# Edge-type counts and their embedding rows kept 128 rows high, 124 of them zero

## The chip, the cores and the metric

The program runs on one core of one Trainium2 chip. The metric is the device time of one execution in microseconds (us), as the median of several executions. TensorE's clock has two levels, 1.2 and 2.4 GHz; the profile gives the granted clock of a stretch as a share of the higher one.

## What is computed

Two graph networks run one after the other over 3125 nodes of 256 features and 50000 edges. The second has three attention layers, and this case is about the end of each of them. Cut to that part, the reference is:

```python
for l in range(N_LAYERS):                         # 3 layers
    Q, K, V = per head, from hidden               # 4 heads of 64
    attn = softmax(Q[src] . K[tgt])               # heads against heads, per edge
    msg  = attn @ V[tgt] + Eemb[l][edge_type]     # 3 edge types
    m    = segment_sum(msg @ Wo[l].T + bo[l], src)
    hidden = relu(layer_norm(hidden + m) * ln_g[l] + ln_b[l])
```

The sum over the edges of a node is linear in the embedding row of each edge's type. So it is enough to know, for each node, how many edges it has in all and of each type: four counts. Their product with four rows (the bias `bo` and the three embedding rows, each already multiplied by `Wo`) gives the same contribution.

## The kernel before

All phases are written by hand for each engine, with semaphores between them: a preparation that sorts the edges into tiles, the first network, an entry stage, and then three times an edge phase (`edges1`) and a stage that turns the sums into the next hidden state (`middle`, and for the last layer the final stage). The four counts of each node are made once, in the first network's node phase, and stored to a tensor in DRAM, `counts` (`cntd`), of 4 rows and 3328 columns.

Nodes are taken in blocks of 128, 25 of them live, and in 13 pairs of blocks. `output(l, p)` in TensorE's part does the pair `p`: for each block it makes one group of matmuls into one 128x256 piece of PSUM, named `y`:

- line L1821: two transposes of the old hidden state (`old`)
- line L1824: four float32 products, one per head, of the sums `acc1` with `wo`; the profile shows each as two records, so eight of them
- line L1828: the product of the counts `cc` (4 rows, 128 columns) with `eb` (4 rows, 256 columns); two records

`eb` is made in each layer's opening by ScalarE from PSUM (L1015). SyncE's queue loads `old` and `cc` (L598, L600), in four buffers, each as soon as the pair four before it is done. The order on TensorE is: an opening with three outputs, then for each pair the turning of the new hidden state (`turn_block`, L1849), the projections of the next layer (L1693, L1703) or in the last layer the two final layers (L1880, L1889), and `output(l, p + 3)`. VectorE makes the layer norm's statistics from `y` and adds biases, ScalarE applies the norm.

In the preparation GpSimd first writes 37 blank pieces of 1 MB over the edge records in DRAM (L686), clears a part of the tile `big` (L688), waits for the blank writes, and then scatters the edge records (L699); for its first scatter it also waits for VectorE's first record.

Of the kernel before, what the change touches and what calls it, by code (L numbers as in the profile page):

```python
# [23 lines left out]
ACT = mybir.ActivationFunctionType  # L24
AX = mybir.AxisListType

P = 128
NODES, HID, EDGES, ATTR = 3125, 256, 50000, 64
# [3 lines left out]
BLOCKS = 26  # L32
NPAD = BLOCKS * P
NWIN = NPAD // WIN
# [4 lines left out]
RING = 4  # L39
BODY = GT * RING  # L40
NEED = (EDGES + RWIN * (P - 1)) // P
ITERS = -(-NEED // BODY)
# [21 lines left out]
OLD = 4  # L64
# [3 lines left out]
def gnn(nc, a, out):  # L68
    ctx = ExitStack()
    with ctx:  # L70
        def sb(name, shape, dt=F32):
            return ctx.enter_context(nc.sbuf_tensor(name, shape, dt))
# [4 lines left out]
        def sems(name, n):  # L77
            return [sem(f"{name}{i}") for i in range(n)]

        def dram(name, shape, dt=F32):  # L80
            return nc.dram_tensor(name, shape, dt).ap()
# [10 lines left out]
        x1d = dram("x1", (NPAD, HID))  # L92
        based = dram("base", (NPAD, HID))
        hTd = dram("hiddenT", (NPAD, HID))
        cntd = dram("counts", (4, NPAD))


        bigf = sb("big", [P, NWIN0 * SEG])
# [3 lines left out]
        ring = sb("ring", [P, BODY * 2 * HID])  # L102
# [4 lines left out]
        banks = [ctx.enter_context(nc.psum_tensor(f"bank{i}", [P, 512], F32)) for i in range(8)]  # L107

        def at(region, off, *shape, parts=P):
            n = 1  # L110
            for d in shape:
                n *= d
            v = region[0:parts, off:off + n]
            if len(shape) == 2:
                v = v.rearrange("p (a b) -> p a b", a=shape[0])
            elif len(shape) == 3:
                v = v.rearrange("p (a b c) -> p a b c", a=shape[0], b=shape[1])
            return v
# [7 lines left out]
        def events(phase, words):  # L126
            return {w: sem(f"{phase}_{w}") for w in words.split()}
# [10 lines left out]
        def hold(eng):  # L138

            eng.sem_inc(entered, 1)  # L140
# [8 lines left out]
        def pairs(eng, body):  # L149

            body(0)
            with eng.Fori(1, BLOCKS // 2) as i:
                body(i)
# [43 lines left out]
        def rows(t, b, n=P):  # L197
            return t[bass.ds(b * P, n), :]

        def row_of(v):  # L200
# [18 lines left out]
               for i in range(STREAMS)]  # L219
# [22 lines left out]
        blank = at(ring, 0, BODY, REC)  # L242
# [55 lines left out]
        cts = [accr[0:4, 4096 + P * s:4096 + P * (s + 1)] for s in range(2)]  # L298
# [12 lines left out]
        eeT = at(ring, 1024, HEADS, 4, parts=DH)  # L311
        mbq, lng, lnb, fb1 = (ring[:, 1040 + o:1040 + o + n] for o, n in ((0, 4), (4, 2), (6, 2), (8, 2)))
        borow = ring[0:1, 1056:1312]
        eb = ring[0:4, 1312:1568]
        old = [at(ring, 1568 + 512 * s, 2, 2, P) for s in range(OLD)]
        oldf = [at(ring, 1568 + 512 * s, 2, HID) for s in range(OLD)]
        cc = [ring[0:4, 3616 + HID * s:3616 + HID * (s + 1)] for s in range(OLD)]
        mwkv = at(ring, 4640, 2, 512)
        mbkv = ring[:, 5664:6176]
        mt = [ring[:, 6176 + HID * s:6176 + HID * (s + 1)] for s in range(2)]  # L320
# [14 lines left out]
        pr = events("pr", "consts idx weights x x_read var root norm hot hot_free rank_psum pos tile_base base_psum below win_psum "  # L335
                          "blank cleared rec pool vstep rstep")
# [9 lines left out]
        n1_hT, n1_in, n1_out = sems("n1_hT", 2), sems("n1_in", 2), sems("n1_out", 2)  # L346
# [5 lines left out]
        mid = events("mid", "eb_psum eb y vstat var root stat t T hT q_psum q kv_psum kv clear")  # L352
# [297 lines left out]
        def _(pool):  # L650
            steps = Steps(pool, pr["pool"])
# [34 lines left out]
                pool.dma_start(rect[bass.ds(i * (BODY * P), BODY * P), :].rearrange("(p k) f -> p k f", k=BODY),  # L686
                               blank).then_inc(pr["blank"], 16)
            steps(pool.memset(bigf[96:128, BLOCKS * HID:], 0.0))  # L688
            pool.wait_ge(pr["blank"], 16 * ITERS)


            def scatter(m):
# [35 lines left out]
            def store_x1(i):  # L728
                for s in range(2):
                    pool.wait_ge(n1["x1"], i * 2 + (s + 1))  # L730
                    hold(pool)
                    pool.dma_start(rows(x1d, i * 2 + s), newx[s]).then_inc(n1_out[s], 16)
                    pool.wait_ge(n1["aggT"], i * 2 + (s + 1))
                    hold(pool)
                    pool.dma_start(cntd[:, bass.ds((i * 2 + s) * P, P)], cts[s]).then_inc(n1_out[s], 16)
            pairs(pool, store_x1)
            for s in range(2):
                pool.wait_ge(n1_out[s], 32 * HALF)
# [5 lines left out]
            def put_hidden(turn_, b):  # L744
                pool.wait_ge(mid["hT"], turn_ * LIVE + (b + 1))
                hold(pool)
                pool.dma_start(rows(hTd, b), mhTf[b % HTS]).then_inc(m_hT[b % HTS], 16)
# [9 lines left out]
            for b in range(LIVE):  # L757
                pool.wait_ge(en["base"], b + 1)
                pool.dma_start(rows(based, b), ibase[b % 2]).then_inc(en_base[b % 2], 16)
                put_hidden(0, b)  # L760
                ws = slice(b * WPB, (b + 1 if b < LIVE - 1 else BLOCKS) * WPB)
                steps(pool.memset(QW[0:64, ws, 64:128], 0.0))
                steps(pool.memset(QW[64:128, ws, 0:64], 0.0))
                steps(pool.memset(work[:, 64 * ws.start:64 * ws.stop], 0.0))
                if b < RING:
                    steps(pool.memset(mk[b], 0.0))
            pool.sem_inc(mid["clear"], 1)
            for s in range(2):
                pool.wait_ge(en_base[s], 16 * turn(s, 2)[1])
# [42 lines left out]
        def _(act_):  # L812
            sc_ = nc.scalar
# [171 lines left out]
            def root(l, p):  # L985
                n = len(live(p))
                act_.wait_ge(mid["var"], l * PAIRS1 + (p + 1))
                hold(act_)
                sc_.activation(mst[p % OLD][1][:, 6, 0:n], mst[p % OLD][1][:, 3, 0:n], ACT.Sqrt).then_inc(mid["root"], 1)

            def norm(l, b):
                st4 = mst[b // 2 % OLD][1]
                act_.wait_ge(mid["stat"], l * PAIRS1 + (b // 2 + 1))
                if b > 1:
                    act_.wait_ge(mid["T"], l * LIVE + (b - 1))
                hold(act_)
                sc_.activation(mt[b % 2], banks[2 + b // 2 % 4][:, HID * (b % 2):HID * (b % 2 + 1)], ACT.Identity,
                               bias=st4[:, 1, b % 2:b % 2 + 1], scale=st4[:, 0, b % 2:b % 2 + 1]).then_inc(mid["t"], 1)
# [13 lines left out]
            def opening(l):  # L1012
                act_.wait_ge(mid["eb_psum"], l + 1)
                hold(act_)
                sc_.activation(eb, banks[7][0:4, 0:HID], ACT.Copy).then_inc(mid["eb"], 1)  # L1015
                root(l, 0)
                norm(l, 0)
                norm(l, 1)
                root(l, 1)
                act_.wait_ge(layer_loads, (l + 1) * 96)  # L1020
# [7 lines left out]
            def middle(l):  # L1028
                opening(l)
                for b in range(LIVE):  # L1030
                    turned(l, b)
                    following(l, b)

            with act_.Fori(0, LAYERS - 1) as l:
                edges1(l)
                middle(l)
            edges1(LAYERS - 1)
            opening(LAYERS - 1)
            act_.wait_ge(node_loads, 160)

# [925 lines left out]
```

## Time and profile before

| | us |
|---|---|
| median of 3 runs (4726.91 to 4734.45) | 4732.59 |
| the profiled execution's own time | 4733.66 |
| its span, first to last instruction | 4732.0 |
| mean granted clock of TensorE | 0.901 |
| TensorE matmuls busy | 3780.4 |
| VectorE busy | 3282.2 |
| GpSimd busy | 2978.5 |
| ScalarE busy | 1241.1 |

The span is the time from the first to the last instruction. An engine's busy time is an average over stages that have different limits; which engine a stage waits for is read from the chain of work and from the idle times in that stage.

### The profile page before, as it was taken

What the parts mean: (1) busy time and instruction counts of PE and PEld (TensorE: products, weight loads), DVE (VectorE), ACT (ScalarE), POOL (GpSimd) and SP (SyncE); (2) the same over time, 40 slices, a digit from 0 to 9 for tenths busy, and PEclk for the clock granted to TensorE, in tenths of its full rate; (3) what the DMA queues carried; (4) which work ended last, traced back from release to release, by engine and by line L of the source; (5) the groups of instructions that cost most, each with busy time, mean ns of one, the idle gap of its engine ahead of it and who ended that gap; (6) DMA issues with size and microseconds to landing.
All of it is one profiled execution on the core that took longest, in us unless ns stands there. A gap on an engine that the chain in (4) does not pass through costs nothing.

```text
span 4732.0 us, 140096 instructions
## 1 busy us (share of the span) xinstructions
PE 3780.4 (80%) x36172; PEld 2913.8 (62%) x36173; DVE 3282.2 (69%) x9313; ACT 1241.1 (26%) x2644; POOL 2978.5 (63%) x3108
## 2 busy tenths in 40 slices
PE   5344537787777977888888888888888989999988
PEld 3122215555554445777777657777776567777777
DVE  9566635666665543888888637888886468888874
ACT  0111104444443122222222222222222222222223
POOL 4477777777774125777777327777774167777751
PEclk7666668778887989999999999999999999999999
DMA  9433327777852225666662236666631356666312
GB/s 386 116 102 100 100 86 136 143 143 142 141 96 55 63 87 160 168 180 167 166 171 52 64 108 164 176 169 168 172 75 48 103 160 175 171 171 172 97 34 69
DMA packets 625196, 621.89 MB, mean 131 GB/s; under 512 B 430254, under 2 KB 490078, under 8 KB 620352
## 3 DMA queue, kind: packets, MB, share of 16 engines
q0 software_dynamic: 196448, 443.25, 34.0%
q1 hardware_dynamic: 417408, 167.04, 15.5%
q10 hardware_dynamic: 11232, 10.23, 0.6%
q8 instruction: 60, 0.98, 0.1%
q14 instruction: 48, 0.39, 0.0%
HBM read 671.77 MB, written 123.01 MB: 168 GB/s over the span
## 4 chain that ended last, share of the span: by engine, by line
PE 46%; issue 17%; DMA 10%; POOL 10%; DVE 8%; ACT 6%; DVEq 1%; ACTq 1%; POOLq 0%; SPq 0%
PE bank L1774 15%; PE bank L1788 7%; ACT side L980 5%; POOL edge_records L699 5%; PE bank L1770 5%; DMA ring<-dst_rows,work 4%; PE bank L1756 4%; POOL ring L721 4%; PE bank L1693 3%; DVE work L1337 3%; PE bank L1824 3%; DMA work<-edge_records 2%; PE bank L1703 2%; DMA ring<-in_attr 1%; PE bank L1669 1%
## 5 line engine op out<-in xcount | busy, mean ns | idle before, releaser
L784 POOL DMA_INDIRECT ring<-kv_rows,work x1776 | 1771.8, 998 | 592.8 <-issue 455.4
L1774 PE MATMUL bank<-big,side 128*128 x7104 | 1062.4, 283 | 0.0
L1774 PEld LDWEIGHTS bank<-big,side 128*128 128x128 f32 x7104 | 939.2, 193 | 49.2
L721 POOL DMA_INDIRECT ring<-dst_rows,work x592 | 590.8, 998 | 190.6 <-issue 162.8
L1770 PE MATMUL bank<-neg,work 128*128 128x256 bf16 x1776 | 485.3, 273 | 217.9 <-ACT side L980 215.0
L1337 DVE TENSOR_REDUCE work<-bank 128x32 f32<-128x512 f32 x888 | 573.7, 682 | 56.1 <-PE bank L1774 54.8
L1390 DVE TENSOR_TENSOR work<-bank,work 128x1024 f32<-128x1024 f32 x444 | 543.7, 1224 | 15.4
L969 ACT ACTIVATE work<-work 128x64 f32<-128x64 f32 x444 | 113.8, 256 | 1674.8 <-DVE work L1348 1667.4
L1361 DVE TENSOR_TENSOR work<-work,bank 128x64 f32 x1776 | 392.8, 221 | 229.6 <-issue 102.6
L1756 PE MATMUL bank<-ident,ring 128*128 128x128 f32 x3552 | 511.5, 282 | 47.5 <-DMA ring<-kv_rows,work 34.5
L1788 PE MATMUL bank<-work,ring 128*64 128x64 f32 x14208 | 512.9, 225 | 23.6 <-DVE work L1361 12.2
L980 ACT ACTIVATE side<-bank 128x512 f32<-128x512 f32 x888 | 484.1, 595 | 112.1 <-PE bank L1756 61.7
L1788 PEld LDWEIGHTS bank<-work,ring 128*64 128x64 f32 x14208 | 460.6, 138 | 86.0 <-issue 56.0
L1756 PEld LDWEIGHTS bank<-ident,ring 128*128 128x128 f32 x3552 | 381.3, 141 | 103.0 <-issue 36.7
L1609 PE MATMUL bank<-big,work 96*128 x1184 | 385.7, 482 | 59.9 <-issue 27.2
L1770 PEld LDWEIGHTS bank<-neg,work 128*128 128x128 bf16 x1776 | 176.5, 99 | 309.7 <-issue 309.7
L1609 PEld LDWEIGHTS bank<-big,work 96*128 96x128 f32 x1184 | 267.3, 237 | 114.7 <-issue 71.9
L1223 DVE TENSOR_TENSOR big<-big,bank 32x260 f32 x592 | 251.0, 424 | 116.8 <-DVE big L1223 110.2
L1234 DVE TENSOR_TENSOR work<-bank,ring 128x512 f32<-128x512 f32 x296 | 204.6, 692 | 183.5 <-DMA ring<-dst_rows,work 102.1
L699 POOL DMA_INDIRECT edge_records<-side,work x196 | 198.4, 1012 | 138.0 <-issue 121.6
L1530 PE MATMUL bank<-work 128*128 128x208 bf16 x392 | 126.4, 343 | 197.6 <-DVE work L1077 136.9
L699 POOL DMA_INDIRECT edge_records<-ring,work x196 | 201.0, 1025 | 93.1 <-issue 58.8
(244 smaller groups left out, 4646.8 us busy)
## 6 DMA issues: line engine op xcount, KB each, us to landing
edge_records<-ring POOLq DMA_DIRECT2D x37, 1024.0 KB, 40.6
work<-edge_records SPq DMA_DIRECT2D x148, 256.0 KB
ring<-kv_rows,work POOLq DMA_INDIRECT x1776
kv_rows<-side SPq DMA_DIRECT2D x75, 256.0 KB, 2.0
work<-edge_packs SPq DMA_DIRECT2D x444, 40.0 KB
hiddenT<-ring POOLq DMA_DIRECT2D x75, 128.0 KB, 2.0
ring<-dst_rows,work POOLq DMA_INDIRECT x592
big<-big SPq DMA_DIRECT2D x36, 256.0 KB, 3.2
```

What stands on the lines that cost most here:

```text
L699: pool.indirect_dma_start(rect, bass.IndirectOffsetOnAxis(ap=slot[z][:, j:j + 1], axis=0), recc[z][:, j, :], None, bounds_check=all_rows, ...
L721: pool.indirect_dma_start(qg[t], None, qrows, bass.IndirectOffsetOnAxis(ap=rec[g][:, k, R_DST:R_DST + 1].bitcast(I32), axis=0), bounds_che ...
L784: pool.indirect_dma_start(kv[t], None, kvrows, bass.IndirectOffsetOnAxis(ap=index[g][:, k:k + 1].bitcast(I32), axis=0), bounds_check=live_ ...
L980: sc_.activation(kTh[z], banks[z][:, :], ACT.Copy).then_inc(e1["T"], 1)
L1337: v.tensor_reduce(sc[:, 2 * z:2 * z + 2, :], banks[2 + z][:, :].rearrange("p (k c n) -> p k c n", k=2, n=WIN), AX.X, ALU.max).then_inc(e1[ ...
L1361: v.tensor_tensor(sums, sums, sum_bank(g)[:, DH * k:DH * (k + 1)].rearrange("p (h n) -> p h n", n=WIN), ALU.add).then_inc(e1["added"], 1)
L1390: v.tensor_tensor(A[:, :, :, :], att[:, :, :].unsqueeze(3).broadcast_to([P, GT, 16, WIN]), pk[g][:, :, 0:WIN].unsqueeze(2).broadcast_to([P ...
L1609: t = mm(banks[2 + 2 * (g % 2) + z][:, HID * (k % 2):HID * (k % 2 + 1)], lh[g % 2][0:R_OH, P * k:P * (k + 1)], big[0:R_OH, bass.ds(ws[k], ...
L1756: t = nc.tensor.transpose(banks[z][:, HID * k + P * j:HID * k + P * (j + 1)], kv[g * GT + 2 * z + k][:, P * j:P * (j + 1)], ident[:, :])
L1770: mm(banks[2 + z][:, cs:cs + 16 * WIN], mk[g][:, P * k:P * (k + 1)], neg[:, :], start=True, stop=False)
L1774: m = mm(banks[2 + z][:, cs + 8 * WIN * j:cs + 8 * WIN * (j + 1)], kT[k][:, P * j:P * (j + 1)], q, start=False, stop=j == 1)
L1788: m = mm(sum_bank(g)[half:half + DH, DH * k:DH * (k + 1)], kv[g * GT + k][:, HID + DH * j:HID + DH * (j + 1)], A[:, k, HEADS * j:HEADS * ( ...
```

## The change

The counts and their embedding rows are held with 128 rows, of which rows 4 to 127 are zero, so that the product of L1828 is one of 128 rows with 128 rows. The tensor `counts` gets 128 rows; the preparation writes zeros to all of it with four DMAs of 32 rows; the node phase still writes rows 0 to 3. `cc` is loaded with 128 rows. `eb` moves from `ring` to a free strip of `bigf`, is cleared once by GpSimd in the entry stage, and ScalarE still writes its rows 0 to 3.

```diff
-        cntd = dram("counts", (4, NPAD))
+        cntd = dram("counts", (P, NPAD))
...
-        eb = ring[0:4, 1312:1568]
+        eb = bigf[:, NWIN * P + 8:NWIN * P + 8 + HID]
...
-        cc = [ring[0:4, 3616 + HID * s:3616 + HID * (s + 1)] for s in range(OLD)]
+        cc = [ring[:, 3616 + HID * s:3616 + HID * (s + 1)] for s in range(OLD)]
...
             steps(pool.memset(bigf[96:128, BLOCKS * HID:], 0.0))
-            pool.wait_ge(pr["blank"], 16 * ITERS)
+            for z in range(4):
+                pool.dma_start(cntd[32 * z:32 * (z + 1), :], bigf[96:128, BLOCKS * HID:BLOCKS * HID + NPAD]
+                               ).then_inc(pr["blank"], 16)
+            pool.wait_ge(pr["blank"], 16 * ITERS + 64)
...
-                    pool.dma_start(cntd[:, bass.ds((i * 2 + s) * P, P)], cts[s]).then_inc(n1_out[s], 16)
+                    pool.dma_start(cntd[0:4, bass.ds((i * 2 + s) * P, P)], cts[s]).then_inc(n1_out[s], 16)
...
+                if b == RING:
+                    steps(pool.memset(eb, 0.0))
...
-                sc_.activation(eb, banks[7][0:4, 0:HID], ACT.Copy).then_inc(mid["eb"], 1)
+                sc_.activation(eb[0:4, :], banks[7][0:4, 0:HID], ACT.Copy).then_inc(mid["eb"], 1)
```

No other instruction is added or taken away. Line numbers behind the insertions grow by up to five, so L1821, L1824 and L1828 become L1826, L1829 and L1833.

On TensorE, at the start of a layer's outputs, the program before has these rows (each row is an instruction of the program with the shape that it writes; `bank` is PSUM, `ring` holds `wo`, `old`, `cc` and `eb`, `work` holds `acc1`):

```order
1100 L1821 MATMUL bank<-ident,ring 128x128 x2
1101 L1824 MATMUL bank<-ring,work 128x256 x4
1102 L1828 MATMUL bank<-ring 128x256
1103 L1821 MATMUL bank<-ident,ring 128x128 x2
1104 L1824 MATMUL bank<-ring,work 128x256 x4
1105 L1828 MATMUL bank<-ring 128x256
```

and the changed one has these:

```order
1100 L1826 MATMUL bank<-ident,ring 128x128 x2
1101 L1829 MATMUL bank<-ring,work 128x256 x4
1102 L1833 MATMUL bank<-big,ring 128x256
1103 L1826 MATMUL bank<-ident,ring 128x128 x2
1104 L1829 MATMUL bank<-ring,work 128x256 x4
1105 L1833 MATMUL bank<-big,ring 128x256
```

The order and the count are the same; only the operand of the third row comes from another tile, and its height, which these rows do not print, is now 128.

On GpSimd, in the preparation, the rows around the first scatter were (`edge_records` is the tensor of sorted edges):

```order
31 L686 DMA edge_records<-ring 128x2048
32 L685 REGISTER_ALU
33 L685 COMPARE_AND_BRANCH
34 L688 MEMSET big 32x20384
35 L699 DMA edge_records<-side,work 75776x128 x7
```

and become:

```order
31 L686 DMA edge_records<-ring 128x2048
32 L685 REGISTER_ALU
33 L685 COMPARE_AND_BRANCH
34 L688 MEMSET big 32x20384
35 L690 DMA counts<-big 32x3328 x4
36 L702 DMA edge_records<-side,work 75776x128 x7
```

Four writes stand between the memset and the wait that precedes the first scatter, and that wait now includes them.

## Rows read from the trace of the kernel before

**Rows 1.** The page: its span, and busy time and share of TensorE's matmuls.

```profile
span 4732.0 us, 140096 instructions
...
PE 3780.4 (80%) x36172; PEld 2913.8 (62%) x36173; DVE 3282.2 (69%) x9313; ACT 1241.1 (26%) x2644; POOL 2978.5 (63%) x3108
```

**Rows 2.** Chain of work that ended last: shares by engine, by line.

```profile
PE 46%; issue 17%; DMA 10%; POOL 10%; DVE 8%; ACT 6%; DVEq 1%; ACTq 1%; POOLq 0%; SPq 0%
PE bank L1774 15%; PE bank L1788 7%; ACT side L980 5%; POOL edge_records L699 5%; PE bank L1770 5%; DMA ring<-dst_rows,work 4%; PE bank L1756 4%; POOL ring L721 4%; PE bank L1693 3%; DVE work L1337 3%; PE bank L1824 3%; DMA work<-edge_records 2%; PE bank L1703 2%; DMA ring<-in_attr 1%; PE bank L1669 1%
```

**Rows 3.** Stretches with outputs: length, busy by engine, clock, DMA.

```profile
core 0: us, PE busy (x) PEld busy (x) DVE busy (x) ACT busy (x) POOL busy (x), PEclk, DMA share, GB/s
2668.00:2825.00 157.00, 146.48 (x841) 92.71 (x841) 65.84 (x256) 36.88 (x90) 25.63 (x38) 0.99 0.31 96
3635.00:3792.00 157.00, 146.48 (x847) 92.84 (x846) 66.23 (x256) 36.51 (x89) 25.61 (x38) 0.99 0.31 96
4595.00:4710.00 115.00, 113.57 (x595) 87.70 (x595) 46.35 (x231) 44.62 (x124) 10.33 (x19) 0.98 0.21 66
```

**Rows 4.** Chain of work, last layer: start, us, what.

```profile
4627.42 1.06 PE bank L1889 x4
4628.48 0.22 PE bank L1821 x2
4628.70 1.73 PE bank L1824 x8
4630.43 0.62 PE bank L1828 x2
4631.05 0.37 PE bank L1821 x2
```

**Rows 5.** Chain of work, first layer's middle stage.

```profile
2694.14 0.37 PE bank L1821 x2
2694.51 1.73 PE bank L1824 x8
2696.24 0.62 PE bank L1828 x2
2696.86 0.37 PE bank L1821 x2
...
2699.59 0.37 PE bank L1849 x2
...
2701.68 0.22 PE bank L1849 x2
...
2706.57 0.37 PE bank L1821 x2
```

**Rows 6.** Source line L1828: matmuls, ns min/median/max, first and last start.

```profile
L1828 PE MATMUL bank<-ring x150: 374/478/791, 2671.6 to 4707.4; 4*128 4x256 f32 x150
```

**Rows 7.** Weight loads, last layer: start, us, in brackets idle before.

```profile
4647.29 0.36 PEld L1821 LDWEIGHTS bank<-ident,ring 128*128 128x128 f32 x2
...
4649.54 0.29 PEld L1828 LDWEIGHTS bank<-ring 4*128 4x128 f32 x2 [0.33 <-issue]
```

**Rows 8.** Timeline, middle stage: ScalarE and VectorE behind TensorE.

```profile
2700.08 0.81 ACT L1008 ACTIVATE ring<-bank,ring 128x128 f32<-128x128 f32 x2 [5.23 <-PE bank L1849]
...
2701.92 0.69 DVE L1301 TENSOR_TENSOR side<-bank,ring 128x512 f32<-128x512 f32 x1 [6.21 <-PE bank L1693]
```

**Rows 9.** Timeline, preparation: VectorE's first record ends, GpSimd's first scatter.

```profile
126.56 0.17 DVE L1139 TENSOR_TENSOR work<-work 128x7 int32<-128x7 int32 x1
...
127.87 1.05 POOL L699 DMA_INDIRECT edge_records<-side,work  x1 [66.00 <-issue]
```

**Rows 10.** Same stretch by windows: columns as in rows 3.

```profile
62.00:112.00 50.00, 31.24 (x196) 21.74 (x194) 47.77 (x41) 0.00 (x0) 0.00 (x0) 0.70 1.01 427
112.00:116.00 4.00, 1.29 (x5) 0.26 (x3) 4.00 (x4) 0.00 (x0) 0.00 (x0) 0.50 0.15 61
116.00:127.00 11.00, 9.01 (x53) 5.79 (x53) 10.33 (x66) 0.00 (x0) 0.00 (x0) 0.76 0.00 0
```

**Rows 11.** DMA issues: count, KB each, median us to landing.

```profile
ring<-x SPq DMA_DIRECT2D x25, 128.0 KB, 3.1
...
ring<-counts SPq DMA_DIRECT2D x36, 4.0 KB
```

**Rows 12.** Timeline: the issue of the counts' load for the fifth pair.

```profile
2675.58 0.37 SPq L600 DMA_DIRECT2D ring<-counts  x1
```

**Rows 13.** Timeline of GpSimd: a memset of 208 columns, at the start.

```profile
5.09 0.27 POOL L666 MEMSET work<- 128x208 f32 x1
```

## The prediction, made before the changed kernel ran

> **What bounds the kernel now.** I read the page first, for the span and the chain of work, then the chain in order of time in the stretches where the changed product stands, then the records of that line and of the weight loads, and last the idle times of the other engines there. The page gives a span of 4732.0 us with TensorE busy for 80% of it [rows 1]. The chain of work says more: 46% of it is TensorE, and of the lines that the change touches L1824 has 3% [rows 2]. So the change can only matter in a small part of the time, and what that part waits for has to be read there.
>
> It is three stretches, one per layer: 157, 157 and 115 us. In them TensorE is busy for 146.48, 146.48 and 113.57 us at 0.98 to 0.99 of the full clock, VectorE for at most 66, ScalarE for at most 45, the DMA engines for a third of the time or less [rows 3]. Where VectorE and ScalarE take up work they had been idle for 6.21 and 5.23 us, until TensorE released them [rows 8]. TensorE sets the pace, and what is taken from its sequence is taken from the time.
>
> **The product itself.** L1828 has 150 records, two for each float32 product, so 75 products: 25 blocks in 3 layers. Their form is 4x128 weights against 4x256 [rows 6]. In the chain the two records take 0.62 us, while the eight records of L1824, which have 128 rows and otherwise the same form and the same target, take 1.73 us, or 0.216 each [rows 4]. Two of that kind are 0.43 us. The short product costs 0.19 us more than a full one would.
>
> There is a second loss, behind it. The two transposes of L1821 take 0.22 us when they follow L1889, a product of full height, and 0.37 when they follow L1828 [rows 4]. The same holds for the transposes of L1849: 0.37 us after L1828, 0.22 after L1693, a full one [rows 5]. That is 0.15 us more. The weight loads show how it comes about: behind L1889 the load for L1821 starts with no idle time before it, while the load for L1828 starts after 0.33 us of idleness [rows 7]. A load of another height is not pulled ahead under the running product. That it is the shape, not the semaphore at the end of a group, shows at L1889: that line also ends a group with a semaphore and loses nothing.
>
> With 128 rows L1828 has the form of L1824 in every respect. Saved per block: 0.62 - 0.43 = 0.19, and 0.37 - 0.22 = 0.15, together 0.34 us. A block's group shrinks from 0.37 + 1.73 + 0.62 = 2.72 to 2.38 us. The first group of each pair in the two middle stages stands behind L1703, whose output tile is only 64 columns wide, and pays its 0.37 for that reason; it keeps it [rows 5]. But each of the 75 products has one successor, so the count of savings is still 75: 75 x 0.34 = **25.5 us**. Per pair of the middle stage it is 0.68 of some 12.4 us; the idle times of 5 to 6 us on the other engines are far more than that, so none of them becomes the limit.
>
> Bounds for this: at least the product's own excess, 75 x 0.19 = 14.3 us, if the successor's loss has another cause. At most, if the weight load's idleness of 0.33 us before L1828 all came on top, 75 x (0.34 + 0.33) = 50; but the chain has the 0.216 per record as the pace of an array that never rests, and below it these products don't go, so I take 25.5 and give the upper end a margin of some us only.
>
> The Trainium skill speaks on both sides. "TensorEngine Tiling (Array Packing)", Key Properties, says that a change of the tiling mode drains the engine, and a product with at most 32 rows uses another mode than one with 128; by that rule two drains a block go, and the trace agrees with the 0.19 and the 0.15. "TensorE: Matmul & The Clock Gate", Step-by-step, says that the row count doesn't matter to a weight load, and by that alone nothing would be saved.
>
> **What is added.** (1) Four zero writes of 32 x 3328 x 4 bytes, together 1.70 MB, behind the blank writes. The engines move 427 GB/s until 112 us, and are idle from 116 us on [rows 10]. At that rate 1.70 MB take 4.0 us, at half of it (the source lies in 32 partitions only) 8 us: done at 120 to 124 us. GpSimd's next step, the first scatter, starts at 127.87 because VectorE's first record ends at 126.73 [rows 9]. Cost 0; the cover is 126.7 - 116 = 10.7 us, and if the writes ran below 1.70 MB / 10.7 us = 159 GB/s, the rest would show one to one. The four issues lie in GpSimd's 66 us of waiting. (2) 39 loads of counts grow from 4 to at most 128 KB [rows 11]. A load of 128 KB on the same queue lands in 3.1 us [rows 11]; the fifth pair's is issued at 2675.58 [rows 12] and its output starts at 2706.57 [rows 5], 31 us later. Three loads stand ahead of other loads in a layer's opening; 3 x 128 KB at 427 GB/s are 0.9 us, and the weights behind them are due some 20 us later. Cost 0. DMA share grows from 0.31 by 128 KB per 12.4 us, 10 of some 427 GB/s. (3) One memset of 128x256 in the entry stage. One of 208 columns takes 0.27 us [rows 13], so 0.33; GpSimd pauses there between blocks, at worst it shows once: 0 to 0.3 us, I take 0.3. (4) ScalarE's copy of 4 rows stays.
>
> **Sum.** -25.5 + 0.3 = -25.2 us against the profiled execution (4733.66, 1.1 us or 0.02% above the median): 4708.5, and against the median of 4732.59: **4707.4 us**, 0.53% faster. A measurement of this kernel can tell some 0.2% (9.5 us) from no change.
>
> **The rivals.**
> - *Half of it.* The product loses its 0.19, the successor keeps 0.37, because the transposes themselves want a pause there. Against it stand the 0.22 of L1821 and L1849 after full products. 4732.6 - 14.3 + 0.3 = 4718.6.
> - *The height is not the cause.* The last product of a group pays for ending it (accumulation stops, a new bank follows), whatever its height. For it: L1828 is the last of its group every time. Against it: L1889 is the last too, with the same 256 columns, and its successor is not late. Then nothing moves: 4733. The Trainium skill's sentence on the row count, in "TensorE: Matmul & The Clock Gate", Step-by-step, would give this too.
> - *The zero writes show in part.* At a third of the rate, 142 GB/s, they take 12.0 us and end 1.3 us late; at a quarter, 107 GB/s, 15.9 us, 5.2 late: 4712.6. Only for it: 32 partitions as source; against it: 10.7 us of cover.
> - *Slower.* The same writes, each carried by one of the sixteen DMA engines: 427 / 16 = 26.7 GB/s, 63.8 us, 53.1 of them beyond the cover, less 25.2 gained: 4760. The sign turns where the writes take 10.7 + 25.2 = 35.9 us, 47 GB/s. Nothing in the trace shows a write so slow except by its size.
>
> **How the numbers follow.** The forecast, 25 us less with a few us of play in the other phases, 0.80; half of it 0.07; height not the cause 0.05; zero writes in part 0.04; slower 0.04. The range reaches from 4700, some us beyond the forecast since the other phases can shift by as much, to 4719, the half case; with the case of partly shown writes inside it holds a little over 8 in 10. Faster by over 0.2% (below 4723.1) are the forecast, the half case and most of the partly shown writes: 0.89. Within 0.2%: 0.07. Slower by over 0.2%: 0.04.
>
> **What the changed profile would show.** L1833 as 128*128 with 150 matmuls, 0.43 us for two in the chain; L1826 and the transposes behind L1833 at 0.22; no idle time before L1833's weight load; the three stretches shorter by some 8.5 us each; the first scatter still near 127.9 us. Wrong it is if the 0.62 stays with the full form, if another engine fills the place (idle time on TensorE at L1693 or L1880 grows), if the first scatter comes later, or if the clock falls in these stretches.

## The result and the profile after

The changed kernel takes 4706.58 us (median of 5 runs, 4700.83 to 4710.68) against 4732.59 before; the ratio is 0.9946 with a 95% interval of 0.9935 to 0.9958, so 0.54% faster. The forecast was 4707.4. The profiled execution has a span of 4709.0 us against 4732.0.

The chain of work in the last layer, with the columns of [rows 4] (start, us, what); L1826, L1829 and L1833 are the lines L1821, L1824 and L1828 of before, L1854 is L1849 and L1894 is L1889:

```profile
4602.99 0.43 PE bank L1894 x2
4603.42 0.22 PE bank L1826 x2
4603.64 1.73 PE bank L1829 x8
4605.36 0.43 PE bank L1833 x2
4605.80 0.22 PE bank L1826 x2
4606.02 1.73 PE bank L1829 x8
4607.74 0.43 PE bank L1833 x2
4608.18 0.22 PE bank L1854 x2
```

The two records of the counts' product now take 0.43 us where [rows 4] has 0.62, and the two transposes behind them take 0.22 where they took 0.37. A block's group is 2.38 us long instead of 2.72. The matmul records of that line (ns min/median/max, first and last start, form) answer to [rows 6]:

```profile
L1833 PE MATMUL bank<-big,ring x150: 379/379/634, 2673.9 to 4685.6; 128*128 128x256 f32 x150
```

The weight loads answer to [rows 7]: neither that of L1833 nor the one behind it has idle time in brackets any more.

```profile
4604.99 0.41 PEld L1833 LDWEIGHTS bank<-big,ring 128*128 128x128 f32 x2
4605.42 0.36 PEld L1826 LDWEIGHTS bank<-ident,ring 128*128 128x128 f32 x2
```

In the middle stages the first transposes of each pair stand behind L1708 (L1703 of before), whose weights have only 64 columns. They keep their 0.37 us, as the prediction had it; in the chain and in the weight loads:

```profile
2706.55 0.37 PE bank L1826 x2
```

```profile
2706.48 0.20 PEld L1826 LDWEIGHTS bank<-ident,ring 128*128 128x128 f32 x2 [0.17 <-issue]
```

Whether the 64 columns are the reason was not tried.

In the preparation the four zero writes and the first scatter stand like this on GpSimd (start, us, in brackets the idle time before and what ended it), and by windows with the columns of [rows 3]; both answer to [rows 9, 10]:

```profile
62.11 1.98 POOL L690 DMA_DIRECT2D counts<-big  x4 [0.29 <-POOL big L688]
127.78 1.14 POOL L702 DMA_INDIRECT edge_records<-side,work  x1 [63.69 <-DVEq L1147]
```

```profile
112.00:116.00 4.00, 1.25 (x6) 0.26 (x3) 4.00 (x4) 0.00 (x0) 0.00 (x0) 0.50 1.07 311
116.00:120.00 4.00, 4.00 (x23) 3.09 (x24) 4.00 (x26) 0.00 (x0) 0.00 (x0) 0.50 0.79 193
120.00:124.00 4.00, 4.00 (x28) 2.35 (x27) 4.00 (x27) 0.00 (x0) 0.00 (x0) 0.82 0.09 23
124.00:127.00 3.00, 1.02 (x5) 0.38 (x4) 2.31 (x16) 0.00 (x0) 0.00 (x0) 1.00 0.00 0
```

The DMA engines are busy until 122 us, and the first scatter starts at 127.78 instead of 127.87: the writes are hidden. In the window 112 to 116 us the engines move 311 GB/s, where [rows 10] has 61. So the zero writes are under way before 116 us, from which the prediction counted their cover. The loads of counts (KB each, median us to landing) are now as large as forecast, and land in 3.2 us:

```profile
ring<-counts SPq DMA_DIRECT2D x36, 128.0 KB, 3.2
```

Stage by stage, from the first or last start of a line that marks each boundary, the two profiled executions compare so:

| stage | before, us | after, us | difference |
|---|---|---|---|
| start to the first store of x1 | 1513.4 | 1516.2 | +2.8 |
| node phase, to its last store | 216.7 | 214.1 | -2.6 |
| entry, to the first gather | 137.4 | 136.0 | -1.4 |
| edges, layer 1 | 796.1 | 799.3 | +3.2 |
| middle 1 (opening to the next gather) | 167.7 | 160.0 | -7.7 |
| edges, layer 2 | 798.5 | 798.6 | +0.1 |
| middle 2 | 167.3 | 160.6 | -6.7 |
| edges, layer 3 | 793.1 | 792.2 | -0.9 |
| last opening to the end | 141.7 | 132.1 | -9.6 |

The three stages with the product give 24.0 of the 23.0 us; the other six move both ways by up to 3.2 us and add up to some +1.0.

### The profile page after: what moved, and what is told of

Same layout as the page of the kernel before. It is cut to its first block, busy times and chain, and to the rows that moved or that the text cites. A ratio compares the mean times of both kernels' runs of the same rounds, so it can differ in the third digit from the quotient of the medians.

```text
span 4709.0 us, 140101 instructions
## 1 busy us (share of the span) xinstructions
PE 3757.2 (80%) x36172; PEld 2926.5 (62%) x36173; DVE 3283.4 (70%) x9313; ACT 1239.9 (26%) x2644; POOL 2981.8 (63%) x3113
## 4 chain that ended last, share of the span: by engine, by line
PE 46%; issue 16%; DMA 10%; POOL 10%; DVE 9%; ACT 6%; DVEq 1%; ACTq 1%; POOLq 0%; SPq 0%
PE bank L1779 15%; PE bank L1793 7%; ACT side L985 5%; POOL edge_records L702 5%; PE bank L1775 5%; DMA ring<-dst_rows,work 4%; POOL ring L724 4%; PE bank L1761 4%; DVE work L1342 3%; PE bank L1698 3%; PE bank L1829 3%; PE bank L1708 2%; DMA work<-edge_records 1%; DMA ring<-in_attr 1%; PE bank L1674 1%
```

## The experiments

Three theories stood against each other. **Shape**: a product that takes up fewer rows of TensorE's array than its neighbours stalls twice, before its weight load and before the next one. **End of group**: the last product of a group pays for ending it. **Place**: the gain comes from `eb` in another tile. Beside them stood the question what the zero writes and the larger loads cost.

### The height, and nothing else

Four kernels have `eb` in the strip of `bigf` with 124 zero rows, keep `counts` at 4 rows, load 4 rows of `cc`, and differ in one number, H = 4, 32, 64 or 96 (cut, against the kernel before):

```diff
-        eb = ring[0:4, 1312:1568]
+        eb = bigf[:, NWIN * P + 8:NWIN * P + 8 + HID]
-        cc = [ring[0:4, 3616 + HID * s:3616 + HID * (s + 1)] for s in range(OLD)]
+        cc = [ring[:, 3616 + HID * s:3616 + HID * (s + 1)] for s in range(OLD)]
...
-                    t = mm(y, cc[q][:, P * j:P * (j + 1)], eb, start=False, stop=True)
+                    t = mm(y, cc[q][0:H, P * j:P * (j + 1)], eb[0:H, :], start=False, stop=True)
```

> The kernel before, with eb in the strip of bigf (128 rows, cleared once) and cc as a tile of 128 rows, but the product still on rows 0 to 3 of both: it has the tile of the change without its height. Shape theory (a product of another height than its neighbours costs 0.34 us a block): two records of 0.62 us in the chain, transposes behind them at 0.37, time as before, 4732 (4725 to 4740). If the place of eb made the gain: 0.43 and 0.22, and 4707.

> As h4_big, with the product on 32 rows (rows 4 to 31 of eb are zero, those of cc hold old finite numbers). If the array has to switch to a tile of 32 rows for it, 32 cost what 4 cost: 0.62 and 0.37, 4732. If the loss shrinks with the number of missing rows: a quarter of it gone, about 4726.

> As h32, on 64 rows. Switch to a smaller tile (64 rows are one too): 0.62 and 0.37, 4732. In proportion to the rows: half the gain, 4720.

> As h32, on 96 rows. Here the two part most: if only tiles of 32 or 64 rows are a shape of their own, 96 rows already run as the full array does, 0.43 and 0.22, 4707; if any height other than 128 stalls, 0.62 and 0.37, 4732; in proportion, 4713.

| H | median, us | ratio to before | 95% interval |
|---|---|---|---|
| 4 | 4734.33 | 1.0002 | 0.9991 to 1.0012 |
| 32 | 4733.53 | 0.9998 | 0.9988 to 1.0009 |
| 64 | 4736.14 | 1.0002 | 0.9992 to 1.0012 |
| 96 | 4707.94 | 0.9939 | 0.9922 to 0.9956 |

The chain of the kernel with 64 rows in the last layer, where L1830 is the product and L1823 and L1851 are transposes:

```profile
4649.06 0.63 PE bank L1830 x2
4649.69 0.37 PE bank L1823 x2
4650.06 1.73 PE bank L1826 x8
4651.78 0.63 PE bank L1830 x2
4652.41 0.37 PE bank L1851 x2
```

and of that with 96 rows:

```profile
4624.78 0.43 PE bank L1830 x2
4625.22 0.22 PE bank L1823 x2
4625.44 1.73 PE bank L1826 x8
4627.17 0.43 PE bank L1830 x2
4627.60 0.22 PE bank L1851 x2
```

The weight loads go the same way: with 4, 32 and 64 rows the load of L1830 has 0.33 us of idle time before it, once for each of the 75 products; with 96 rows it has none.

Place falls with H = 4: the new tile alone changes nothing. A loss in proportion to the missing rows falls with 64, which pays all of it, and with 96, which pays none. What counts is whether the product has 64 rows or fewer, or 96 or more; between these two nothing was run. Of the shape theory's two readings the one in which up to 64 rows are a shape of their own holds, and the stricter one (anything but 128 stalls) falls. The zero writes of the change were not in these kernels, so the gain doesn't need them.

### Where the short product stands

`batched4` is the kernel before, still with 4 rows, but the short products of a pair's two blocks stand together (cut; the wait for `eb` moves in front of them):

```diff
-                           old[q][:, j, k, :], ident[:, :], start=k == 0, stop=False,
+                           old[q][:, j, k, :], ident[:, :], start=k == 0 and j == 0, stop=False,
...
-                    t = mm(y, cc[q][:, P * j:P * (j + 1)], eb, start=False, stop=True)
+                for j in range(n):
+                    t = mm(banks[2 + p % 4][:, HID * j:HID * (j + 1)], cc[q][:, P * j:P * (j + 1)], eb, start=False,
+                           stop=j == n - 1)
```

> The kernel before, 4 rows, but the short products of a pair's two blocks stand together behind both blocks' other products. Two changes of height a pair instead of four. Shape theory: 36 pairs x 0.34 = 12 us less, 4720. If each short product pays for itself: 4732.

It took 4718.08 us, ratio 0.9969 (0.9958 to 0.9979). That is 15 us less than before by the ratio and 10 to 20 by its interval, and holds the 12 that were expected. Its chain:

```profile
4625.43 1.73 PE bank L1824 x8
4627.16 0.22 PE bank L1821 x2
4627.38 1.73 PE bank L1824 x8
4629.11 1.06 PE bank L1829 x4
4630.16 0.37 PE bank L1851 x2
```

Four short records in a row take 1.06 us. With 0.62 for the first two, as before, 0.43 or 0.44 is left for the next two: a short product behind a short one runs at full pace. The weight loads of the line are idle 39 times before they start, once for each pair and each layer's last block, instead of 75 times. The loss belongs to the change between a low and a full height, not to the low height.

`midgroup4` is the kernel before with the short product between the second and the third head:

```diff
                     for h in range(HEADS):
+                        if h == 2:
...
+                            mm(y, cc[q][:, P * j:P * (j + 1)], eb, start=False, stop=False)
+                        t = mm(y, acc1[:, b, h, :], wo[:, h, :], start=False, stop=h == HEADS - 1)
```

> The kernel before, 4 rows, with the short product between the second and the third head of the group instead of at its end. Shape theory: it stalls in its new place (0.62, and about 0.2 more for the two heads behind it), and the transposes behind the group's end take 0.22; the time stays within some 5 us of 4732. If the end of a group cost the time, the product would take 0.43 here and the last head's records and the transposes would be the late ones.

One run gave 4740.5 us, 6 us above the median of the kernel before on the same chip (4734.20) and 8.5 above the 4732 of the expectation, which had allowed some 5. The chain, where L1828 is the short product and L1829 the heads:

```profile
4645.21 0.22 PE bank L1821 x2
4645.43 0.87 PE bank L1829 x4
4646.30 0.62 PE bank L1828 x2
4646.92 1.06 PE bank L1829 x4
4647.98 0.22 PE bank L1821 x2
```

and the weight loads at the same place:

```profile
4646.22 0.29 PEld L1828 LDWEIGHTS bank<-ring 4*128 4x128 f32 x2 [0.33 <-issue]
4646.85 0.73 PEld L1829 LDWEIGHTS bank<-ring,work 128*128 128x128 f32 x4 [0.33 <-issue]
4647.60 0.36 PEld L1821 LDWEIGHTS bank<-ident,ring 128*128 128x128 f32 x2
```

The stall has moved with the short product. The group still ends, and its end costs nothing: the transposes behind it take 0.22 us. The end-of-group theory falls. Behind the short product stand float32 heads instead of transposes, and they lose 1.06 - 0.87 = 0.19 us instead of 0.15. A group is 0.22 + 0.87 + 0.62 + 1.06 = 2.77 us long, 0.05 more than before, or 4 us over 75 blocks; the 2 to 3 us beyond that are less than single runs of one kernel differ by.

### The price of the whole product

`no_product` is the kernel before without the product; the contributions of the bias and of the edge types are left out of the sum, and the last head ends the group.

```diff
-                    t = mm(y, cc[q][:, P * j:P * (j + 1)], eb, start=False, stop=True)
```

> The kernel before without the product of the counts with eb (the contributions of the bias and of the edge types are left out of the sum). It measures the short product's whole price: 75 x (0.62 + 0.15) = 58 us by the chain, 4675. If its price were only its own two records: 75 x 0.62 = 46, 4686; if it ran as a full one does and lost nothing: 32, 4700.

It took 4673.92 us, ratio 0.9876 (0.9859 to 0.9892), which is 59 us less by the ratio and 60 by the medians (4734.20 for the kernel before on the same chip). The product's price was its two records and its successor's delay, 75 x 0.77 = 58 us, and all of it stood in the time. The change took 26 of these; what is left is 75 x 0.43.

### What the zeros cost

`h128_stale` has full height, but no zero writes and small loads; the 124 lower rows of `cc` hold old finite numbers and meet the zero rows of `eb`. Against the kernels of the first experiment only H = 128 is new.

> Full height without the zeros in DRAM: eb has 124 zero rows, counts stays at 4 rows, cc is loaded with 4 rows, and its other rows hold what the edge phase left there, finite numbers that meet zero rows. No zero writes in the preparation and small loads of counts. If these are hidden, as predicted, the time is that of the change, 4707 (4701 to 4712), and the first scatter stays at 127.8 us; if they cost something, this is faster by that, 4700 or less.

It took 4710.55 us, ratio 0.9943 (0.9929 to 0.9957); the change has 0.9946. No difference can be told, and its first scatter starts at 127.5 us. In the change, then, the zero writes and the larger loads are hidden, and they are not needed either.

`zeros8` is the change with eight times the zero writes:

```diff
-        cntd = dram("counts", (P, NPAD))
+        cntd = dram("counts", (8 * P, NPAD))
...
-            for z in range(4):
+            for z in range(32):
```

> The change with a counts tensor of 1024 rows, all of it cleared by 32 writes in the preparation: 13.6 MB instead of 1.7. It measures the rate of such writes and the cover. At 427 GB/s they take 32 us and end near 144 us, 17 us behind the point from which the first scatter is free to go: first scatter near 145, time 4724. At half the rate 64 us: first scatter near 176, time 4756.

One run gave 4761.47 us. GpSimd, and the windows with the columns of [rows 3]:

```profile
62.26 15.46 POOL L690 DMA_DIRECT2D counts<-big  x32 [0.29 <-POOL big L688]
180.60 1.07 POOL L702 DMA_INDIRECT edge_records<-side,work  x1 [102.88 <-DMA counts<-big]
```

```profile
120.00:140.00 20.00, 5.07 (x33) 2.67 (x30) 18.18 (x81) 0.00 (x0) 0.00 (x0) 0.67 0.99 204
140.00:160.00 20.00, 0.00 (x0) 0.00 (x0) 2.46 (x13) 1.51 (x2) 0.00 (x0) 0.50 0.99 204
```

The first scatter comes 52.8 us later. The time grows by 54.9 against the median of the change, and by 50.8 between the two profiled spans. So this place is on the chain, and what the cover doesn't hide shows about one to one. These writes run at 204 GB/s, half of the 427 of the blank writes. For the change this is 1.70 MB / 204 GB/s = 8.4 us.

The cover is longer than the prediction's 10.7 us. In the change the last zero write is issued at 63.6 us and lands at most 58.5 us later, so by 122.1 us; in `zeros8` the last one lands by 179.6. The two differ by 57.5 us for seven times 1.70 MB, which is 8.2 us each. Counted back from 122.1, the change's writes begin near 114 us, while the blank writes run out, and 4.6 us are left until VectorE's record is ready at 126.7.

### The same fix in the node phase

The node phase has two products of one row for each of 26 blocks, each between full ones, in the kernel before L1670 and L1677. `node_full` gives them 128 rows on top of the change:

```diff
+        fb128 = ring[:, 7168:7936]
+        cts128 = [accr[:, 4096 + P * s:4096 + P * (s + 1)] for s in range(2)]
...
+            steps(pool.memset(fb128, 0.0))
             barrier(pool, B_PREP)
...
-                mm(banks[2 + s][:, :], cts[s][0:1, :], fb[:, 0:512], start=False, stop=True)
+                mm(banks[2 + s][:, :], cts128[s], fb128[:, 0:512], start=False, stop=True)
...
-                        mm(banks[4 + s][:, 0:256], cts[s][0:1, :], fb[:, 512:768], start=False, stop=True)
+                        mm(banks[4 + s][:, 0:256], cts128[s], fb128[:, 512:768], start=False, stop=True)
```

> The change, and the same for the two products of one row in the node phase (L1670 and L1677 of the kernel before, 26 blocks each): the row of biases gets 127 zero rows by one memset in the preparation, the counts' tile is read at 128 rows. Shape theory: each product 0.19 us shorter, the product behind it 0.20, so 0.8 us a block on TensorE. The chain of that stage has one block's products of each pair in it, so 13 x 0.8 = 10 us less, at most 26 x 0.8 = 21, less 0.8 for the memset: 4697 (4686 to 4699). If the loss belonged to the end of a group and not to the height: nothing for L1674 behind L1670, 4707.

> h128_stale with the node phase of node_full. Same as node_full within the measurement if the zero writes and the larger loads cost nothing: 4697.

`node_full_stale` is the same on top of `h128_stale`. They took 4706.71 and 4706.87 us, ratios 0.9932 (0.9917 to 0.9948) and 0.9940 (0.9924 to 0.9955). Neither can be told from the change, and the expected 10 us are not there by the medians. TensorE did get its time back. Of the change (L1675 and L1682 are the products of one row):

```profile
1573.62 1.05 PE bank L1675 x2
1574.67 1.06 PE bank L1679 x4
1575.73 0.62 PE bank L1682 x2
1576.35 1.08 PE bank L1679 x4
```

With full height these take 0.86, 0.86, 0.43 and 0.86 us, as the chain of `node_cut` shows further on: 0.80 less a block, 21 us in 26 blocks. Window 1515 to 1730 us, of the change and then of `node_full`:

```profile
1515.00:1730.00 215.00, 199.56 (x763) 98.02 (x762) 111.24 (x252) 38.68 (x97) 27.36 (x50) 0.98 0.19 59
```

```profile
1515.00:1730.00 215.00, 178.48 (x744) 104.42 (x744) 112.45 (x263) 39.38 (x100) 27.25 (x50) 0.97 0.20 60
```

In the same window it is busy for 21 us less, though some of that is that the stage ended at 1721. But the stage, from the first to the last store of x1, went only from 214.1 to 207.6 us, and from 218.6 in `h128_stale` to 214.2 in `node_full_stale`: 4 to 7 of the 21. The wait for the store of the counts had stayed as it was. From the waits of `node_full` in that stage (engine and line, releaser, us in total, times, longest):

```profile
ACT work L915 <- DMA counts<-work: 124.8, 24, 7.2
```

ScalarE may write the next counts only when the old ones are stored, and GpSimd issues that store behind the store of x1, which waits for VectorE. Already in the change 12.4% of the chain in this stage (1530 to 1710 us) is that store; with TensorE shorter it is 22.4%. `node_cut` gives the store of the counts its own semaphore and issues it first:

```diff
-                    pool.wait_ge(n1["x1"], i * 2 + (s + 1))
-                    hold(pool)
-                    pool.dma_start(rows(x1d, i * 2 + s), newx[s]).then_inc(n1_out[s], 16)
                     pool.wait_ge(n1["aggT"], i * 2 + (s + 1))
                     hold(pool)
-                    pool.dma_start(cntd[0:4, bass.ds((i * 2 + s) * P, P)], cts[s]).then_inc(n1_out[s], 16)
+                    pool.dma_start(cntd[0:4, bass.ds((i * 2 + s) * P, P)], cts[s]).then_inc(n1_cnt[s], 16)
+                    pool.wait_ge(n1["x1"], i * 2 + (s + 1))
+                    hold(pool)
+                    pool.dma_start(rows(x1d, i * 2 + s), newx[s]).then_inc(n1_out[s], 16)
...
-                need(act_, n1_out[s], i, 0, i * 32)
+                need(act_, n1_cnt[s], i, 0, i * 16)
```

> node_full, where the two products of the node phase lost their stalls (TensorE's busy time of the stage fell by 21 us) but the stage shortened by less than half of that, because ScalarE's copy of the next counts waits for the store of the old ones, which GpSimd issues behind the store of x1. Here the counts' store has its own semaphore and is issued before the store of x1. If that wait was what kept the time: the stage falls from 208 us to TensorE's busy time of it, 178 to 185, and the whole to 4682 (4674 to 4690). If VectorE's row of operations between two blocks is the next limit at more than 7.5 us a block: stage 195 or more, 4692 or more.

It took 4671.69 us, ratio 0.9872 (0.9848 to 0.9897): 1.3% faster than the kernel before and clearly faster than the changed one. The stage is 182.4 us long, and its chain is TensorE alone (a stretch of it; L1679 and L1686 are the products that had one row):

```profile
1565.26 3.63 PE bank L1678 x8
1568.89 0.86 PE bank L1679 x2
1569.74 0.86 PE bank L1683 x4
1570.61 0.43 PE bank L1686 x2
1571.04 0.86 PE bank L1683 x4
```

The stage's 182.4 us are in the range that was expected for it. The total was expected at 4682 (4674 to 4690) and came out 10 us lower, below the range. The stage gives 31.7 of the 34.9 us between the medians of the change and of `node_cut`, which stem from separate comparisons. Against `node_full` the stage gives 25.2 of 35.0 us, and 7.6 more lie in the entry stage, 132.4 us against 140.0 (136.0 in the change, 137.4 before). The last store of counts is no longer behind the last store of x1 there; whether that makes the entry start earlier was not tried apart. The new order of the stores was not run with the short products, so how much of the stage's 25.2 us would come without the full height is open.

## Why the prediction was right

- **TensorE sets the pace of the three stretches.** Right. `no_product` gave back the product's whole price, and the three stages became shorter by 7.7, 6.7 and 9.6 us, where 25 x 0.34 = 8.5 were expected. The idle times of VectorE and ScalarE in [rows 8] had room for it.
- **0.19 us in the product.** Right: 0.62 became 0.43 in the chain.
- **0.15 us in its successor.** Right: 0.37 became 0.22 behind L1833, at the upper level of the clock. The half rival falls with that.
- **It is the height.** Right against the two other causes, end of group (`midgroup4`) and place (`h4_big`). The prediction had argued it from L1889 alone. The prediction's sentence "a load of another height is not pulled ahead" was too wide: 96 rows beside 128 are pulled ahead.
- **75 x 0.34 = 25.5 us.** Right. The medians give 26.0, with 20 to 31 by the interval, and the three stages of the two profiles 24.0. The stages' differences from 8.5 can be read off the chains, and most of them are products that ran longer or shorter at the lower level of the clock. In the opening of layer 1 the first group's heads took 3.41 us against 2.93, and the product behind them 0.74 instead of 0.43: 0.79 in all, which leaves 7.7. The clock was at 0.73 in the change's window 2673 to 2676 us and at 0.99 in the window 2671 to 2674 before. In layer 2 the heads took 3.41 against 2.79, the product 0.85 and the next transposes 0.38 instead of 0.43 and 0.22, and the last copy of the queries 3.10 against 2.45: 1.85 in all, which leaves 6.7. In the last layer the heads took 3.41 us in both. From the opening to the start of TensorE's last group of products it took 124.1 us against 132.8, 8.7 less; that group then took 1.10 us against 2.05 at a clock of 0.50. The prediction had no term for such shifts. That they and the other phases nearly cancel is luck. Whether any of them follows from the change was not tried.
- **The zero writes cost nothing.** Right; `zeros8` shows about half the rate of the blank writes, so 8.4 us, where the prediction had 8 for that case. Its cover was too short: it counted from 116 us, but [rows 10] has the engines at a share of 0.15 already from 112 on, and the writes began before 116. The margin was 4.6 us, not 10.7 - 8.4 = 2.3. The slower rival's rate of 26.7 GB/s is far from the 204 measured.
- **The larger loads cost nothing.** Right: `h128_stale` doesn't have them and is not faster.
- **The memset** takes 0.32 us, 0.33 was assumed. Whether it shows is below what a measurement can tell.

"TensorEngine Tiling (Array Packing)" of the Trainium skill, Key Properties, says that a change of the tiling mode drains TensorE, and its section Available Configurations lists modes of 32, 64 and 128 rows. All heights that were run agree with it: 4, 32 and 64 stall, 96 does not. That a product of few rows gets such a mode by its height alone is read into the times; no trace shows the mode itself.

"TensorE: Matmul & The Clock Gate" of the Trainium skill, Step-by-step, says that the row count doesn't matter for the time of a weight load. The traces nearly agree, with a median of 183 ns for 4 rows and 190 for 128, but that doesn't give the time of a short product among full ones.

## What to carry to other kernels

A product of 64 rows or fewer among full ones can cost more than a full one (here in float32, with 256 and 512 columns): look in the weight loads for idle time before it and before its successor. Fill it up with zero rows, or put the short ones together, which gave some 15 of the 26 us here. It is enough that one of the two operands has zeros there, as long as the other holds finite numbers, so the zeros needn't be made in DRAM. And look first at what else waits in that stage: the same fix gave its whole 26 us where TensorE was the chain, and 4 to 7 us of 21 where a store was waited for beside it.

## What the runs showed of the hardware

- 4, 32 and 64 rows cost the same between products of 128 rows (0.62 or 0.63 us for two records of 256 columns, then 0.15 to 0.19 us on the next), 96 rows cost what 128 do (0.43 and nothing). The prediction had not asked where between few rows and 128 the step lies; heights from 65 to 95 were not run.
- The loss didn't grow with the columns: a product of one row cost 0.19 us more than a full one with 256 columns (0.62 against 0.43) and with 512 (1.05 against 0.86).
- DMA writes from 32 partitions, 13.3 KB of each, ran at 204 GB/s; those from 128 partitions, 8 KB of each, issued by the same engine, at 427. Which of the two differences makes it was not tried.
